# A new order of work on every engine of an adaptive-LayerNorm transformer block

**Trace summary.** One profiled execution on the slowest core, in us unless ns is written; L12 is line 12 of the kernel. 1 busy time (PEld: TensorE's weight loads), 2 busy tenths in 40 slices (PEclk: granted clock), 3 DMA queues, 4 the chain that ended last, 5 costly groups with the idle time before them and its releaser, 6 DMA issues.

```text
span 130.2 us, 2450 instructions; the slowest of 8 cores (122.3 to 130.2 us)
## 1 busy us (share of the span) xinstructions
PE 97.2 (75%) x619; PEld 65.4 (50%) x619; DVE 109.5 (84%) x256; ACT 76.8 (59%) x296; POOL 67.1 (52%) x102
## 2 busy tenths in 40 slices
PE   4932999778909999775998669995675368797471
PEld 4922867445508755463446434542254137567361
DVE  1999699998933977979979999999999998779911
ACT  3030136899973799999999998997421203122020
POOL 6866509975800200088424056448679796583500
PEclk9995589965555799999999999999999975569985
DMA  2890000372929657627390000000000100100101
GB/s 81 152 273 15 0 0 3 124 205 54 223 52 234 225 184 210 118 78 249 93 220 14 0 3 5 0 0 0 0 0 3 45 3 0 40 0 0 40 0 40
DMA packets 9337, 9.72 MB, mean 75 GB/s; under 512 B 870, under 2 KB 8680, under 8 KB 9324
## 3 DMA queue, kind: packets, MB, share of 16 engines
q1 hardware_dynamic: 9036, 9.43, 27.0%
q10 hardware_dynamic: 288, 0.13, 0.4%
HBM read 5.89 MB, written 3.68 MB: 73 GB/s over the span
## 4 chain that ended last, share of the span: by engine, by line
PE 24%; DVE 22%; ACT 16%; issue 16%; POOL 8%; DMA 8%; SPq 2%; DVEq 0%; POOLq 0%
ACT probs L687 14%; DMA k_stack<-split_dram 5%; PE bank L1355 3%; DMA split_dram<-kv_lo 3%; PE bank L1277 3%; PE score_ps L1218 3%; DVE xn L293 3%; PE bank L1238 3%; DVE h L1061 2%; PE score_ps L1319 2%; DVE neg_max L849 2%; PE score_ps L1355 2%; DVE h_mag L820 2%; PE bank L1342 1%; PE score_ps L1330 1%
## 5 line engine op out<-in xcount | busy, mean ns | idle before, releaser
L687 ACT ACTIVATE probs<-score_ps,neg_max 128x256 f32<-128x256 f32 x128 | 59.0, 517 | 4.3 <-DVE neg_max L849 4.0
L849 DVE TENSOR_REDUCE neg_max<-score_ps 128x2 f32<-128x512 f32 x64 | 42.2, 680 | 6.0 <-PE score_ps L1218 5.9
L687 ACT ACTIVATION_READ_ACCUMULATOR probs<-score_ps,neg_max 128x1 f32 x128 | 32.0, 250 | 0.0
L1218 PE MATMUL score_ps<-v_stack,k_stack 128*128 128x256 f32 x96 | 23.4, 340 | 6.7 <-ACT probs L687 3.5
L1218 PEld LDWEIGHTS score_ps<-v_stack,k_stack 128*128 128x128 f32 x96 | 15.4, 203 | 18.8 <-issue 17.7
L1277 PE MATMUL bank<-probs,q_z 128*32 128x256 f32 x256 | 19.0, 388 | 3.2 <-DVE q_z L930 2.4
L1277 PEld LDWEIGHTS bank<-probs,q_z 128*32 128x32 f32 x256 | 6.1, 108 | 8.9 <-issue 5.3
L1218 PE MATMUL score_ps<-first_kv 32*128 32x256 f32 x32 | 8.8, 402 | 2.3 <-ACT probs L687 2.0
L722 ACT ACTIVATE hid_T<-bank 118x384 f32<-118x384 f32 x6 | 2.7, 490 | 11.3 <-PE bank L1342 11.2
L537 POOL TENSOR_TENSOR rstd<-var,minus_half 128x2 f32<-128x2 f32 x4 | 2.9, 734 | 12.3 <-DVE var L861 12.3
L1218 PEld LDWEIGHTS score_ps<-first_kv 32*128 32x128 f32 x32 | 5.7, 245 | 5.3 <-issue 5.2
(11 more groups left out here) (145 smaller groups left out, 211.0 us busy)
## 6 DMA issues: line engine op xcount, KB each, us to landing
split_dram<-kv_hi SPq DMA_DIRECT2D x6, 256.0 KB, 2.5
split_dram<-kv_lo SPq DMA_DIRECT2D x6, 256.0 KB, 3.2
v_stack<-split_dram SPq DMA_DIRECT2D x3, 512.0 KB, 4.5
k_stack<-split_dram SPq DMA_DIRECT2D x12, 128.0 KB, 4.9
mod_bc<-mod_dram SPq DMA_DIRECT2D x4, 256.0 KB, 4.7
x_in<-x SPq DMA_DIRECT2D x4, 128.0 KB, 4.0
out<-out_t SPq DMA_DIRECT2D x4, 128.0 KB, 1.7
w_ff<-w_ffn SPq DMA_DIRECT2D x2, 192.0 KB, 5.0
```

The costliest lines, as they stand in the source:

```text
L687: after(nc.scalar.activation(probs[p][:, h, a, :], score_ps[:, j % 4, a, :], ACT.Exp, bias=neg_max[:, p, n:n + 1], accum_out=row_sum[:, p, ...
L849: after(nc.vector.tensor_reduce(neg_max[:, b % 2, 2 * j:2 * j + 2 * heads], score_ps[:, banks, :, :].rearrange("p b a n -> p (b a) n"), AX ...
L1218: done = nc.tensor.matmul(score_ps[:, j % 4, a, :], k_rows, v_rows, start=True, stop=True)
```

**Timings so far.**

| what | value |
|---|---|
| time of 3 runs, median (lowest to highest) | 133.06 us (131.76 to 133.3) |
| the profiled execution's own time | 131.75 us |
| span of its slowest core (core 7), all cores | 130.2 us, 122.3 to 130.2 us |
| granted TensorE clock of core 7, mean | 0.853 of full speed |
| busy: PE, DVE, ACT, POOL | 97.2, 109.5, 76.8, 67.1 us |
| busy of DVE / ACT from 70 to 80 us (10 us) | 9.96 / 9.77 us |
| busy of DVE / ACT from 110 to 120 us (10 us) | 7.80 / 2.19 us |
| VectorE maxima of the scores, 64 | 42.2 us |
| ScalarE exponentials, 128, and their sum read-outs | 59.0 and 32.0 us, overlapping |

**Task.**

```python
mod = (silu(c) @ wmod).reshape(32, 6, 1, 128)
sa, ca, ga, sb, cb, gb = (mod[:, i] for i in range(6))
ga = (2 * (ga >= 0) - 1) * maximum(abs(ga), 0.25)      # gb likewise
h = layernorm(x) * (1 + ca) + sa
q, k, v = ((h @ W + b).reshape(32, 16, 8, 256) for (W, b) in ((Wq, bq), (Wk, bk), (Wv, bv)))
attn = softmax(einsum('bhdt,bhds->bhts', k, v) * temperature, axis=-1)
x = x + ga * einsum('bhdt,bhts->bhds', q, attn).reshape(32, 256, 128)
h = layernorm(x) * (1 + cb) + sb
# fp4(): per block of 16, divide by max|.|/6, round to a grid of 8 magnitudes, multiply back
gate, up = fp4(h) @ fp4(w_gate).T, fp4(h) @ fp4(w_up).T
x = x + gb * (fp4(silu(gate) * up) @ fp4(w_down).T)
```

**Patch.** The order of the steps is new on all five engines. `zero_bias` and `zero_select` (memsets of the bias rows, the row of ones and the selection matrix) go from GpSimd to VectorE. SyncE issues its first loads in another order, and splits the `load_mod` issues. On VectorE, ScalarE, GpSimd and TensorE, weight steps (`ff_*`) and the `h2_*` and `hid_*` steps take other places between the steps of attention. TensorE, in nearly all its steps, now carries the last wait on the instruction itself instead of in an instruction of its own (`scores` is shown; `residual2` on VectorE likewise). The three warm-ups are shorter by two transposes each and stand together, and ScalarE gets a small `Tanh` after the last exponential.

```diff
-WARM = (16, 8, 6, 6)
+WARM = (14, 6, 4, 6)
...
-            for n in range(4):
-                load_x(n)
-            load_bias(); load_w_qkv()
-            for n in range(3):
-                load_ff(n)
-            load_gates_w(); store_split(1, 0, 0); store_split(1, 1, 0); store_split(1, 0, 1); store_split(1, 1, 1)
-            load_v_stack(1)
+            load_x(0); load_bias(); load_w_qkv(); load_x(1); load_ff(0); load_x(2); load_gates_w(); load_ff(1)
+            load_ff(2); load_x(3); store_split(1, 0, 0); store_split(1, 1, 0); store_split(1, 0, 1)
+            store_split(1, 1, 1); load_v_stack(1)
...
-            zero_select(0); zero_select(1); zero_bias(); zero_q(); rstd1_pow(0)
-            for n in range(4):
-                zero_k(1, n)
-            rstd1_pow(1); ff_scale(1); normalise1(1); rstd1_pow(2); normalise1(2); ff_y(2); rstd1_pow(3)
+            zero_k(1, 0); zero_q(); rstd1_pow(0); rstd1_pow(1); zero_k(1, 1); normalise1(1); rstd1_pow(2)
+            zero_k(1, 2); zero_k(1, 3); normalise1(2)
...
+            ff_scale(1); zero_k(0, 3); ff_sub(0); ff_rescale(0); q_scaled(0); rstd1_pow(3); normalise1(3); ff_y(2)
+            ff_sub(1); rstd2_pow(0); ff_rescale(1); normalise2(0); q_scaled(1); scale2(0); shift2(0); ff_add(2)
+            h2_scale(0); ff_sub(2); h2_y(0); h2_sub(0); residual1(1); h2_rescale(0); rstd2_pow(1); h2_scale(1)
...
+            def zero_bias():
+                nc.vector.memset(b_pad[:, :].bitcast(F32), 0.0).then_inc(pad_zeroed, 1)
+                nc.vector.memset(ones_r[:, :].bitcast(F32), 1.0).then_inc(pad_zeroed, 1)
+
+
+            def zero_select(i):
+                nc.vector.memset(select[:, 2 * i:2 * i + 2, :, :].bitcast(F32), 0.0).then_inc(select_zeroed, 1)
...
-            selection(0, 0); selection(0, 1); stats1_rows(0); selection(1, 0); stats1_rows(1); selection(1, 1)
-            variance1(0); stats1_rows(2); condition_silu(); normalise1(0); biases(); shift_and_scale()
-            for n in range(3):
-                ff_max(n)
-            variance1(1); ff_scale(0); stats1_rows(3); ff_recip(0); v_hi(0); k_hi(0); v_lo(0); k_lo(0); ff_y(0)
-            gates(); variance1(2); ff_scale(2); ff_recip(1); ff_recip(2); stack_out(1); ff_y(1); max_one(0, 0)
-            variance1(3); ff_exponent(0); k_hi(1); max_one(0, 1); k_lo(1); v_hi(1); max_one(0, 2); v_lo(1)
-            for n in range(3, 7):
+            zero_bias(); zero_select(0); selection(0, 0); stats1_rows(0); selection(0, 1); variance1(0)
+            zero_select(1); normalise1(0); condition_silu(); selection(1, 0); stats1_rows(1); shift_and_scale()
+            biases(); ff_max(0); ff_scale(0); selection(1, 1); stats1_rows(2); variance1(1); v_hi(0); k_hi(0)
+            v_lo(0); k_lo(0); gates(); stack_out(1); variance1(2); max_one(0, 0); ff_recip(0); max_one(0, 1)
+            max_one(0, 2); stats1_rows(3); k_hi(1); max_one(0, 3); v_hi(1); max_one(0, 4); v_lo(1); max_one(0, 5)
+            k_lo(1); max_one(0, 6); ff_y(0); max_one(0, 7); ff_max(1); ff_exponent(0)
+            for n in range(8, 11):
                 max_one(0, n)
-            ff_magic(0); ff_exponent(1); ff_add(0)
-            for n in range(7, 10):
-                max_one(0, n)
-            ff_magic(1); ff_exponent(2); max_one(0, 10); ff_add(1); max_one(0, 11); max_one(0, 12); ff_magic(2)
-            gates_floor(); max_one(0, 13); gates_signed(); max_one(0, 14); max_one(0, 15); ff_rescale(2)
-            max_one(1, 0); k_hi(2); max_one(1, 1); k_lo(2); row_sums_inv(0); v_hi(2); max_one(1, 2); v_lo(2)
-            for n in range(3, 12):
+            gates_floor(); ff_max(2); ff_magic(0); k_hi(2); max_one(0, 11); ff_recip(1); max_one(0, 12); ff_add(0)
+            max_one(0, 13); max_one(0, 14); k_lo(2); max_one(0, 15); v_hi(2); max_one(1, 0); max_one(1, 1)
+            row_sums_inv(0); ff_y(1); max_one(1, 2); v_lo(2); max_one(1, 3); ff_exponent(1); max_one(1, 4)
+            ff_magic(1); max_one(1, 5); gates_signed()
+            for n in range(6, 10):
                 max_one(1, n)
-            gate1(0); max_one(1, 12); residual1(0); max_one(1, 13); stats2_rows(0); max_one(1, 14); variance2(0)
-            max_one(1, 15); k_hi(3); v_hi(3); k_lo(3); v_lo(3); max_one(2, 0); row_sums_inv(1); h2_max(0)
-            max_one(2, 1); max_one(2, 2); h2_recip(0); max_one(2, 3); max_one(2, 4); h2_exponent(0); max_one(2, 5)
-            h2_magic(0); max_one(2, 6); h2_add(0)
-            for n in range(7, 11):
+            ff_scale(2); variance1(3); max_one(1, 10); max_one(1, 11); ff_recip(2); max_one(1, 12); gate1(0)
+            ff_add(1); residual1(0); max_one(1, 13); ff_exponent(2); max_one(1, 14); stats2_rows(0); max_one(1, 15)
+            variance2(0); k_hi(3); max_one(2, 0); v_hi(3); ff_magic(2); v_lo(3); k_lo(3); max_one(2, 1)
+            row_sums_inv(1)
+            for n in range(2, 5):
                 max_one(2, n)
-            gate1(1); max_one(2, 11); max_one(2, 12); stats2_rows(1); max_one(2, 13); variance2(1); max_one(2, 14)
-            scaled_norm2(1); shifted_norm2(1); silu(0, 0); max_one(2, 15); max_one(3, 0); h2_max(1); max_one(3, 1)
-            row_sums_inv(2); times_up(0, 0); h2_recip(1); max_one(3, 2); hid_max_half(0, 0); max_one(3, 3); silu(0, 1)
-            h2_exponent(1); max_one(3, 4); h2_magic(1); times_up(0, 1); row_sums_inv_part(3, 0); max_one(3, 5)
-            hid_max_half(0, 1); q_scaled_part(3, 0)
-            for n in range(6, 9):
-                max_one(3, n)
-            hid_recip_half(0, 0); max_one(3, 9); gate1(2); row_sums_inv_part(3, 1); max_one(3, 10); max_one(3, 11)
-            hid_exponent_half(0, 0); max_one(3, 12); q_scaled_part(3, 1); hid_magic_half(0, 0); stats2_rows(2)
-            hid_recip_half(0, 1); variance2(2); max_one(3, 13); scaled_norm2(2); max_one(3, 14)
-            row_sums_inv_part(3, 2); shifted_norm2(2); q_scaled_part(3, 2); max_one(3, 15); h2_max(2)
-            hid_exponent_half(0, 1); silu(1, 0); hid_magic_half(0, 1); h2_recip(2); row_sums_inv_part(3, 3)
-            hid_add_half(0, 1); silu(1, 1); h2_exponent(2); q_scaled_part(3, 3); times_up(1, 0); h2_magic(2)
-            times_up(1, 1); hid_max_half(1, 0); hid_max_half(1, 1); gate1(3); hid_scale_half(1, 1)
...
+            h2_max(0); max_one(2, 5); h2_recip(0); max_one(2, 6); max_one(2, 7); h2_exponent(0); max_one(2, 8)
+            h2_magic(0); h2_add(0); ff_rescale(2); gate1(1); max_one(2, 9); max_one(2, 10); stats2_rows(1)
+            variance2(1); max_one(2, 11); scaled_norm2(1); shifted_norm2(1); max_one(2, 12); h2_max(1)
+            max_one(2, 13); h2_recip(1); silu(0, 0); max_one(2, 14); max_one(2, 15); max_one(3, 0); h2_exponent(1)
+            times_up(0, 0); h2_magic(1); hid_max_half(0, 0); max_one(3, 1); row_sums_inv(2); max_one(3, 2)
+            hid_recip_half(0, 0); max_one(3, 3); silu(0, 1); max_one(3, 4); times_up(0, 1); max_one(3, 5)
+            hid_max_half(0, 1); max_one(3, 6); max_one(3, 7); hid_exponent_half(0, 0); row_sums_inv_part(3, 0)
+            hid_recip_half(0, 1); max_one(3, 8); gate1(2); q_scaled_part(3, 0); hid_magic_half(0, 0); max_one(3, 9)
+            max_one(3, 10); stats2_rows(2); hid_exponent_half(0, 1); max_one(3, 11); variance2(2)
+            hid_magic_half(0, 1); max_one(3, 12); row_sums_inv_part(3, 1); silu(1, 0); max_one(3, 13)
+            scaled_norm2(2); q_scaled_part(3, 1); shifted_norm2(2); hid_add_half(0, 1); row_sums_inv_part(3, 2)
+            h2_max(2); max_one(3, 14); h2_recip(2); times_up(1, 0); max_one(3, 15); hid_max_half(1, 0)
+            q_scaled_part(3, 2); h2_exponent(2); h2_magic(2); silu(1, 1); row_sums_inv_part(3, 3)
+            hid_recip_half(1, 0); q_scaled_part(3, 3); times_up(1, 1); hid_max_half(1, 1); hid_scale_half(1, 1)
+            gate1(3); hid_recip_half(1, 1); residual1(3); stats2_rows(3); hid_exponent_half(1, 0); variance2(3)
...
             def scores(b, j):
-                p, h = b % 2, head(j)
+                p, h, n = b % 2, head(j), b * H + j
                 if b == 0 and j < G:
                     pe.wait_ge(first_stack[j], 1)
                 elif j == 0:
                     wait_stacks(pe, b)
-                if b * H + j > 3:
-                    pe.wait_ge(exped, 2 * (b * H + j - 3))
                 g, rows = h // R, slice(32 * (h % R), 32 * (h % R) + 32)
...
-                    done = nc.tensor.matmul(score_ps[:, j % 4, a, :], k_rows, v_rows, start=True, stop=True)
+                    done = after(nc.tensor.matmul(score_ps[:, j % 4, a, :], k_rows, v_rows, start=True, stop=True),
+                                 exped, 2 * (n - 3), first=n > 3 and a == 0)
...
-            warm_up(0); warm_up(1); condition(); x_transpose(0); warm_up(2); kv_proj(0); q_proj(0); gates()
-            first_stacks(0); x_transpose(1); first_stacks(1); first_stacks(2); scores(0, 0); kv_proj(1); scores(0, 1)
-            scores(0, 2); first_stacks(3); q_proj(1)
-            for j in range(3, 6):
-                scores(0, j)
...
+            for n in range(3):
```

(145 more changed lines are left out.)

204 lines of the change are left out of this document (60 added, 144 removed).

**Effect.** Faster: a run takes 6.2% less time than it did.

The new kernel takes 124.0 us (median of 4 runs, 123.75 to 124.58) where the kernel before took 133.18 us beside it (131.76 to 134.41). The ratio is 0.938, with a 95% interval of 0.933 to 0.943.

A forecast was written before the change was run, and what follows sets the result against it. The prediction took VectorE to bound the kernel, with ScalarE nearly full beside it from 80 to 90 us. Its terms, 3.3 + 1.0 - 1.9 + 2.7 = 5.1 us of gain, gave 128.0 us, range 123.5 to 131.7 us.

The forecast's parts named there:

- the start: Batch 0's normalisations and selection copies, no longer held by GpSimd's memsets: 3.3 us and 1.0 us of gain.
- the selection copies: First copies on VectorE lose about 3 us, but VectorE makes the memsets itself: 1.0 us of gain kept.
- the step that took this lead for time at the end: Counting the 3.3 us off the path to the first scores in full in the kernel's gain.
- the step that looked for held time only at the start: VectorE loses no arithmetic, so time comes only from where it is held or idle; held at the start.
- Batch 1's stacks start 1.9 us later relative to the first scores: Batch 1's last low part follows batch 0's sixth maximum instead of its third: a loss of 1.9 us.
- Earlier feed-forward steps and TensorE's waits fill 2.7 us of idle VectorE: VectorE's idle gaps, 6.0 us from 30 to 50 us and 2.2 from 110 to 120: about 2.7 us gained.
- The way to the other side: Batch 1's stacks land no earlier, feed-forward steps among the maxima hold up the exponentials: about 134 us.

The follow-up runs named there:

- the second half: Kernel before, with the new order only behind the last maximum and exponential of batch 1, TensorE's waits as before: 128.57 us, ratio 0.982.
- new first half: New kernel's order, zeroing, warm-ups and loads up to batch 1's last maximum and exponential, then mainly the order and waits of before: 129.53 us, ratio 0.990.
- second half and waits: Kernel before with the new order behind batch 1's last maximum and exponential, and TensorE's waits on its instructions: 125.98 us, ratio 0.959.
- The new order with the waits apart: The new kernel with TensorE's steps written as before, each wait in an instruction of its own: 126.34 us, ratio 0.967 to the kernel before.

**Why the prediction was right in direction and too small.**

The measured gain is 9.2 us (133.2 to 124.0), the forecast was 5.1 us, and the range held the time. The main cause of the outcome is the order of the second half, which shortens VectorE's feed-forward work behind the last exponential: there, in the tail, VectorE's busy time fell from 29.7 to 24.3 us and the stretch from 36.8 to 30.9 us (medians of the cores; about 4.6 us of the difference remain between cores at the same clock). The larger part of that is hold, as far as the traces tell: before, 15 of VectorE's steps there were stretched, by 6.8 us in all, each ending shortly after a GpSimd instruction that ran when it started, and in the new kernel 7 are, by 2.4 us. With that half of the order alone the kernel took 128.6 us against 131.2 (ratio 0.982, 0.968 to 0.996), and together with TensorE's waits carried by its instructions 126.0 us (0.959), 70% of the whole gain in those runs (5.2 of 7.4 us). The new first half adds the rest. Taken one by one, the second half (0.982), the waits (0.988) and the first half (0.990) have intervals that overlap, so their ranking by time is not shown.

The range held the time, near its lower end, partly by luck: the sum behind it counted on the start, which gave 1.0 to 1.5%, and missed the hold in the tail.

- *VectorE is held at the start by GpSimd's memsets, and that is 3.3 us off the path to the first scores, with 1.0 us more from the selection copies.* The hold was real: 3.68 us fell to 0.41 in the new kernel, and to 0.60 where only GpSimd's four zeroings of the key stack were moved one step back. In place of the 1.0 us, the normalisations start 1.6 us earlier (medians of the cores). The first maximum even came 6.6 us earlier; the new order also puts weight steps of VectorE behind it and the warm-ups ahead of batch 0's projections, and their shares were not tried apart. But the step that took this lead for time at the end failed. With the new first half alone the lead was 6.1 us at the first maximum and 1.1 us at the last exponential, and the kernel took 129.5 us against 131.2 (0.990). The four zeroings moved alone gave nothing (1.003). And the step that looked for held time only at the start was too narrow: VectorE's busy time fell from 109.5 to 100.8 us in all on the slowest cores, though no arithmetic was taken from it, and the steps no longer held in the tail make about 4 us of that.
- *Batch 1's stacks start 1.9 us later relative to the first scores.* Right in kind, somewhat larger: on the slowest cores the load of the stacks starts 13.7 us after the first maximum instead of 11.3, 2.4 us later, and the lead falls from 6.6 to 3.9 us between the first maximum and batch 1's first exponential, 2.7 us.
- *Earlier feed-forward steps and TensorE's waits fill 2.7 us of idle VectorE.* This term was mis-sized, and it is the step that failed most. It was looked for in gaps of two stretches, which did not close (8.4 us idle from 30 to 50 us, 2.8 from 110 to 120). What paid was busy time and not idle time: 5.4 us less of it in the tail. A smaller part is moved work, as 7 of 73 steps now stand among the maxima; the larger is that steps which stayed are no longer held, such as the two `h` steps of the last batch, 1.01 us each before and 0.35 after. How much of the tail each of the two gave was not tried apart. Batches 2 and 3 became longer for it (32.9 to 35.6 us with the second half alone, both at the upper clock), so that the last exponential came 0.9 us later there, while the tail gave back 4.8 us, 3.6 of them at the same clock. In the whole kernel the early lead pays for that stretch: the last exponential is at 89.7 us, and at 91.3 with the same second half and waits behind the old first half.
- *TensorE's waits* were only named in that term. Alone they gave 1.2% (129.9 us against 131.2). The new order with the waits apart took 126.3 us, and whole 123.8. From ScalarE's copy to the down projection that reads it, the wait as an instruction of its own left 0.35 us, and 0.05 us where the first matmul carried it.
- *The way to the other side*, stacks that land no earlier and maxima that hold up the exponentials, took place in part: 5.2 of the 6.6 us of lead were gone by the last exponential, a part of them at the wait for the stacks. The tail outweighed it.

Open stays which of the many moved steps of the second half pays, why batches 2 and 3 become longer, and what of the first half's 1% to 1.5% is zeroing, load order or warm-ups. None of these was tried apart.

**What to carry to other kernels.**

Ask of an early lead what it meets next: here 6 us at the first maximum were 1 us at the last exponential. Of the loss, 2.2 us were gone by the first exponential of batch 1, whose stacks have to land first, and 2.8 us went in batches 1 to 3. Measure the tail by cutting windows at the last step of the full stretch, and look at the limiting engine's steps in it one by one: where the same step lasts two or three times as long as elsewhere, see what GpSimd does beside it, before you count its time as work that would have to be moved. Compare such stretches at like clocks: here 1.2 us of a tail's gain of 4.8 us went with the clock. Where an engine takes a step straight from another one in a chain, let the instruction carry the wait: at 0.3 us for the hop that was measured, it came to 1.2% of this kernel.

**What the runs showed of the hardware that was not expected.**

GpSimd's four memsets in a row (8.18 to 11.80 us) held two small VectorE steps for the whole row of them, 3.68 us, to 11.95 us, not for one memset of 0.95 us. GpSimd's row in the timeline of the kernel before:

```profile
8.18 3.62 POOL L513 MEMSET k_stack<- 128x1024 f32 x4
```

VectorE's copies out of PSUM were not held: beside the moved zeroings, from 11.96 to 15.59 us, batch 0's high and low parts took 0.41 to 0.48 us each, as they did before with GpSimd nearly idle. The Trainium skill, in "SBUF — State Buffer", section "Who interferes with whom", says that VectorE in a two-port mode and GpSimd exclude each other from a shared pair of SBUF ports, and that the first to issue keeps it for the whole instruction while the other fully blocks. The trace agrees that the loser stands still rather than slows down, and adds that it can stand through four instructions. In the tail GpSimd's arithmetic seems to have held VectorE's steps in the same way: all 15 stretched steps of each core of the kernel before ended shortly after a GpSimd instruction that ran when they started, 0.03 to 0.38 us on the slowest core.

TensorE's granted clock fell early where it had stood idle. Windows of the kernel before, from 8 to 14 and from 14 to 20 us:

```profile
8.00:14.00 6.00, 2.38 (x13) 2.35 (x14) 5.72 (x10) 1.17 (x3) 3.81 (x5) 0.68 0.27 85
14.00:20.00 6.00, 6.00 (x27) 4.23 (x26) 4.80 (x21) 1.44 (x3) 2.36 (x5) 0.75 0.00 1
```

The new kernel, in the same stretches:

```profile
8.00:14.00 6.00, 5.64 (x29) 3.77 (x30) 5.51 (x19) 2.01 (x5) 3.00 (x5) 1.00 0.29 90
14.00:20.00 6.00, 5.17 (x30) 3.73 (x29) 5.63 (x13) 6.00 (x25) 5.46 (x8) 1.00 0.26 89
```

Before, TensorE waited 3.28 us for the held normalisations, and on the slowest core the clock stands at its lower level (1.2 GHz) from 10.1 to 17.0 us, in which it makes batch 0's projections. With the four zeroings moved alone it stands there from 10.6 to 14.1 us, and in the new kernel it stays at the upper level (2.4 GHz) to 21.9 us. With the zeroings moved alone the normalisations ended 2.2 us earlier and batch 0's first high part started 2.6 us earlier (medians of the cores), so the hold cost somewhat more than its own length. How much of the 6.6 us the clock made is not shown, since the new kernel also has all its warm-ups ahead of the projections.
